# Edge flags and turned one-hots made by VectorE from broadcast destination rows; ScalarE fetches a third tile of rows in pass two as well

### What is the reference?

```python
# layer 0: mean and maximum over the incoming edges
agg_sum = segment_sum(x[src], dst, n)
hp      = relu(x @ W_pool + b_pool)
agg_max = segment_max(hp[src], dst, n)
...  # linear layers, batch norm, leaky relu
x = layernorm(x + layer0)
# layer 1: attention over the edges
E     = edge_attr @ We + be
score = exp(clip((K[src] * Q[dst] / sqrt(12) * E).sum(over a head), -5, 5))
out   = segment_sum(V[src] * score, dst) / (segment_sum(score, dst) + 1e-6)
x = layernorm(x + out)
```

### What does the change do?

Pass one: `dst` is loaded for two groups at a time, broadcast over 96 partitions (`near`, with one element ahead); VectorE compares each element with the one before it and writes the flag row `keepC` directly. The four flag matmuls and ScalarE's copy of them are gone. Pass two: `dst` is broadcast over 64 partitions (`near2`); VectorE compares it with each partition's node number (`slots`) and writes `stC`. The four turning matmuls and ScalarE's copy are gone. ScalarE issues the broadcast loads in both passes, and in pass two the loads of `edge_attr` that SyncE issued before. In pass two ScalarE also fetches the rows of a third tile in each 32 groups (in pass one it did so already), while SyncE fetches the rows of the other two with nothing else in between.

```diff
-            lends = 0 <= which <= 1 and 0 <= g < BODIES * SPAN and (g < T0 // BODY * SPAN or which < 2)
+            lends = which >= 0 and 0 <= g < BODIES * SPAN and (g < T0 // BODY * SPAN or which < 2)
...
+        def load_ends_pair(eng, i, r, before):
+            b, first = r // 2 % 2, (i * R + r) * GE
+            many = TAIL if isinstance(i, int) and i * R + r == FULL else 2 * GE
+            to = near if before else near2
+            eng.dma_start(to[:, b, 0:many + 1] if before else to[:, b, 0:many],
+                          dst[bass.ds(first - before, many + before)].rearrange("(a c) -> a c", a=1)
+                          .to_broadcast([D if before else W, many + before])).then_inc(s_row[b], 16)
...
 # SyncE, pass two
-            def body(i, steps):
-                for k in steps:
-                    if k % 2 == 0 and not (isinstance(i, int) and i * R + k < R):
-                        sp.wait_ge(s_T, freed(i, k + 1, R))
-                        load_pair(i, k)
-                    ...
-                    fetch_rows(sp, SP, side_row2, which, part * 8, part * 8 + 8, kv_table, side2, s_fetched2)
+            def tile(n, which):
+                ...
+                fetch_rows(sp, SP, side_row2, which, 0, P, kv_table, side2, s_fetched2)
...
 # ScalarE, pass one
-                    act.wait_ge(s_scan, freed(i, r, 2))
-                    act.copy(xeC[0:D, r % 2, :], bank[0][0:D, :])
-                    act.copy(keepC[:, r % 2, :], bank[1][0:D, :]).then_inc(s_xec, 1)
+                    act.wait_ge(s_hpT, freed(i, r, 2))
+                    act.copy(xeC[0:D, r % 2, :], bank[0][0:D, :]).then_inc(s_xec, 1)
...
+                        act.wait_ge(s_keep, ready(i, r - 1))
+                        load_ends_pair(act, i, r + 2, 1)
...
 # ScalarE, pass two
-                    act.wait_ge(s_T, ready(i, r))
-                    act.copy(stC[:, r % 2, :], bank[1][0:W, :]).then_inc(s_tc, 1)
...
+                    if r % 2 == 0 and 2 <= g <= FULL - 2:
+                        act.wait_ge(s_tc, ready(i, r - 1))
+                        load_ends_pair(act, i, r + 2, 0)
+                        act.wait_ge(s_Te, ready(i, r - 1))
+                        if g < FULL - 2:
+                            load_pair(act, i, r + 2)
...
+                    if 1 <= at <= 28:
+                        c0, c1 = ((at - 1) * 32) // 28, (at * 32) // 28
+                        if half == 0:
+                            fetch_rows(act, ACTE, side_row2, 2, c0 * 4, c0 * 4 + 4, kv_table, side2, s_fetched2)
+                        elif c1 > c0 + 1:
+                            fetch_rows(act, ACTE, side_row2, 2, c0 * 4 + 4, c1 * 4, kv_table, side2, s_fetched2)
...
                     if live(r):
                         window(r)
                         T_copy(r)
+                        next_loads(r)
+                    own_rows(r, 0)
                     if live(r - 2):
                         copy_indices(act, i, r - 2, s_kvg, s_idx2)
                         exp(r - 2)
+                    own_rows(r, 1)
...
 # VectorE
+                def same_node(r):
+                    at = r % 2 * GE
+                    dve.wait_ge(s_row[r // 2 % 2], row_done(i, r, (16, 0)))
+                    dve.wait_ge(s_scan, freed(i, r, 2))
+                    pair = near[:, r // 2 % 2, :]
+                    dve.tensor_tensor(keepC[:, r % 2, :], pair[:, at + 1:at + 1 + GE], pair[:, at:at + GE],
+                                      ALU.is_equal).then_inc(s_keep, 1)
...
+                def turned_one_hot(r):
+                    at = r % 2 * GE
+                    dve.wait_ge(s_row[r // 2 % 2], row_done(i, r, (16 * TURNS + 16, 16 * TURNS)))
+                    dve.wait_ge(s_EQ, freed(i, r, 2))
+                    dve.tensor_scalar(stC[:, r % 2, :], near2[:, r // 2 % 2, at:at + GE],
+                                      slots[:, bass.ds(i * R + r, 1)], 1.0, ALU.is_equal, ALU.mult).then_inc(s_tc, 1)
...
 # TensorE, pass one
-                    for j in range(J):
-                        last = pe.matmul(bank[1][0:D, j:GE:J],
-                                         keep[:, bass.ds(i * R + r, 1), j].to_broadcast([P, D]), identb[:, :],
-                                         start=True, stop=True)
...
 # TensorE, pass two
-                    for j in range(J):
-                        last = pe.matmul(bank[1][0:W, j * P:(j + 1) * P], S[:, r % R, j, :], ident[:, :], start=True,
-                                         stop=True)
-                    last.then_inc(s_T, 1)
...
-                        last = pe.matmul(bank[4 + b][:, j * D:(j + 1) * D], stC[:, b, j * P:(j + 1) * P],
+                        last = pe.matmul(bank[4 + b][:, j * D:(j + 1) * D], stC[:, b, j:GE:J],
                                          qwin[:, b, :], start=True, stop=True)
```

More of the change, by code:

```diff
@@ L96, in build @@
         rel = sb("rel", [P, NG, 2, J])
-        keep = sb("keep", [P, NG, J], BF16)
+        small = sb("small", [P, 2 * NG])
+        row_no = sb("row_no", [W, 1])
         base_i = sb("base_i", [1, NG], I32)
@@ L124, in build @@
         ident = sb("ident", [P, P])
-        identb = sb("identb", [P, P], BF16)
         first_row = sb("first_row", [P, P])
@@ L151, in build @@
         shs = sb("shs", [D, 1])
-        small = keep[:, :, :].rearrange("p g j -> p (g j)").bitcast(F32)
+        slots = small[0:W, 400:400 + NG]
+        near = flat[0:D, NG * J:NG * J + 2 * (2 * GE + 4)].rearrange("p (b c) -> p b c", b=2).bitcast(I32)
+        near2 = flat[0:W, 6592:6592 + 4 * GE].rearrange("p (b c) -> p b c", b=2).bitcast(I32)
         lnst = small[:, 0:K7 * 6].rearrange("p (k c) -> p k c", k=K7)
@@ L221, in build @@
         s_x1T, s_x1c, s_kv, s_kvD, s_kvA = sem("s_x1T"), sem("s_x1c"), sem("s_kv"), sem("s_kvD"), sem("s_kvA")
-        s_idx2, s_S2, s_T, s_tc, s_EQ = sem("s_idx2"), sem("s_S2"), sem("s_T"), sem("s_tc"), sem("s_EQ")
+        s_idx2, s_S2, s_tc, s_EQ = sem("s_idx2"), sem("s_S2"), sem("s_tc"), sem("s_EQ")
+        s_keep, s_row = sem("s_keep"), [sem("s_row0"), sem("s_row1")]
         s_p1, s_p2, s_p3, s_clip, s_exp = sem("s_p1"), sem("s_p2"), sem("s_p3"), sem("s_clip"), sem("s_exp")
@@ L231, in build @@
         s_hp, s_hpc = sem("s_hp"), sem("s_hpc")
-        s_ends2, s_used2, s_edge2, s_kqv, s_kqvc, s_mask = (
-            sem("s_ends2"), sem("s_used2"), sem("s_edge2"), sem("s_kqv"), sem("s_kqvc"),
+        s_ends2, s_edge2, s_mask = (
+            sem("s_ends2"), sem("s_edge2"),
             sem("s_mask"))
@@ L283, in body_turn, with row_done, load_pair @@
             return (i + r // R) // BODY * BODY if isinstance(i, int) else i + r // SPAN * BODY
+        def load_ends_pair(eng, i, r, before):
[5 more added lines that the diff above has]
+                          .to_broadcast([D if before else W, many + before])).then_inc(s_row[b], 16)
+        def row_done(i, r, whole):
+            return landed(i, r, 16) + whole[r // 2 % 2]
+        ea_v = edge_attr[0:FULL * GE, :].rearrange("(g p j) c -> p g (j c)", p=P, j=J)
+        def load_pair(eng, i, r):
+            eng.dma_start(ea[:, r % R:r % R + 2, :, :].rearrange("p g j c -> p g (j c)"),
+                          ea_v[:, bass.ds(i * R + r, 2), :]).then_inc(s_ea[r % R // 2], 16)
         def fetch_number(eng, row, which, group, done):
@@ L383, in _ @@
             sp.wait_ge(s_zero, 1)
+            sp.wait_ge(s_rel, 1)
+            sp.dma_start(near[:, 0, 0:1], dst[0:1].rearrange("(a c) -> a c", a=1).to_broadcast([D, 1])).then_inc(s_row[0], 16)
+            sp.dma_start(near[:, 0, 1:2 * GE + 1], dst[0:2 * GE].rearrange("(a c) -> a c", a=1).to_broadcast([D, 2 * GE])
+                         ).then_inc(s_row[0], 16)
+            load_ends_pair(sp, 0, 2, 1)
             for i in range(NK):
@@ L432, in _ @@
                     load_ends(c, s_ends)
[L434 to L438, removed]
             sp.wait_ge(s_bn, 1)
@@ L442, in _ @@
             fetch_number(sp, side_row2, 1, SPAN - 1, s_number)
-            load_pair(0, 0)
-            load_pair(0, 2)
+            load_pair(sp, 0, 0)
+            load_pair(sp, 0, 2)
             def store_table(i, k0, k1):
@@ L486, in _ @@
-            sp.wait_ge(s_kvtab, 16 * (NK + 1))
[L487 to L500, removed]
@@ L503, in _ @@
[L503 to L511, removed]
+            def tile(n, which):
+                sp.wait_ge(s_number[which], n * 16 + (NUMBERED[which] + 16))
+                sp.sem_inc(s_tick, 1)
+                sp.wait_ge(s_spliced[which], n * BODY + SPLICED[which])
+                sp.sem_inc(s_tick, 1)
+                fetch_rows(sp, SP, side_row2, which, 0, P, kv_table, side2, s_fetched2)
@@ new lines, in _ @@
+            sp.wait_ge(s_kvtab, 16 * (NK + 1))
+            load_ends_pair(sp, 0, 0, 0)
+            load_ends_pair(sp, 0, 2, 0)
+            with sp.Fori(0, BODIES - 1) as n:
+                tile(n, 0)
+                fetch_number(sp, side_row2, 0, n * SPAN + (SPAN + SPAN // 2 - 1), s_number)
+                tile(n, 1)
```

(88 more changed lines are left out.)

### What did one profiled run look like?

The page is one execution under the profiler, slowest core; times in us unless marked ns, Lnnn a source line. Parts: engine busy times, 40 slices in busy tenths (PEclk is TensorE's granted clock), DMA queues, the critical chain, the costliest instruction groups (busy, mean ns, idle before and its releaser), DMA issues.

```text
span 4141.6 us, 125732 instructions
## 1 busy us (share of the span) xinstructions
PE 3824.6 (92%) x30300; PEld 3326.7 (80%) x30300; DVE 2289.2 (55%) x5932; ACT 1495.4 (36%) x4259; POOL 3019.7 (73%) x3185
## 2 busy tenths in 40 slices
PE   7989998999899899899799999999999999999998
PEld 6777787787787787787688888888888888888887
DVE  6555555555455455555645555555555555555676
ACT  3333333333333333333433333333333333333344
POOL 7777777777777777777367777677777777777776
PEclk9999999999999999999799999999999999999999
DMA  3222222222222212221144444444444444444444
GB/s 95 42 42 43 43 43 42 43 43 42 43 42 43 43 42 42 43 42 41 52 113 118 122 118 115 113 115 119 119 120 118 115 115 119 118 115 117 119 131 110
DMA packets 227529, 337.67 MB, mean 82 GB/s; under 512 B 89357, under 2 KB 175672, under 8 KB 226824
## 3 DMA queue, kind: packets, MB, share of 16 engines
q0 software_dynamic: 126688, 233.82, 23.1%
q1 hardware_dynamic: 95736, 96.07, 7.8%
q10 hardware_dynamic: 4400, 0.55, 0.1%
HBM read 322.97 MB, written 7.22 MB: 80 GB/s over the span
## 4 chain that ended last, share of the span: by engine, by line
SPq 30%; PE 29%; issue 21%; POOL 12%; DMA 4%; DVE 2%; ACTq 1%; ACT 1%; DVEq 0%; POOLq 0%
SPq L296 19%; POOL kvg L567 11%; SPq L292 9%; PE bank L1358 6%; PE bank L1369 5%; PE bank L1401 4%; PE bank L1418 4%; PE bank L1360 3%; DMA kvg<-in_x_dram,idx 2%; PE bank L1410 2%; SPq L437 2%; PE bank L1519 1%; PE bank L1538 1%; PE bank L1555 1%; PE bank L1528 1%
## 5 line engine op out<-in xcount | busy, mean ns | idle before, releaser
L567 POOL DMA_INDIRECT kvg<-kv_table,idx x1588 | 1503.6, 947 | 549.3 <-issue 418.1
L567 POOL DMA_INDIRECT kvg<-in_x_dram,idx x1577 | 1493.9, 947 | 497.4 <-issue 458.0
L898 DVE TENSOR_TENSOR_SCAN scan<-keepC,scan,bank 96x512 f32<-96x512 bf16 x403 | 514.1, 1276 | 457.0 <-PE bank L1369 425.0
L1358 PE MATMUL bank<-ident,kvg 128*96 128x128 f32 x3224 | 455.3, 287 | 147.7 <-DMA kvg<-in_x_dram,idx 67.3
L1188 DVE COPY qwin<-bank 64x96 f32<-64x96 f32 x403 | 100.6, 250 | 805.8 <-PE bank L1555 678.9
L1418 PEld LDWEIGHTS bank<-S,scanE 128*96 128x96 f32 x3224 | 339.0, 168 | 249.7 <-issue 239.2
L1358 PEld LDWEIGHTS bank<-ident,kvg 128*96 128x96 f32 x3224 | 393.9, 174 | 174.1 <-DMA kvg<-in_x_dram,idx 86.5
L654 ACT COPY scanE<-bank 128x384 f32<-128x384 f32 x403 | 192.7, 478 | 855.1 <-PE bank L1410 687.2
L1519 PE MATMUL bank<-ident,S 128*64 128x128 f32 x3224 | 469.7, 292 | 13.7 <-DVE S L881 13.5
L1538 PE MATMUL bank<-qwin,scan 64*128 64x96 f32 x3224 | 464.7, 285 | 0.0
L1369 PE MATMUL bank<-eaC,w_pool 97*96 97x512 f32 x806 | 447.8, 638 | 0.0
(11 more groups left out here) (172 smaller groups left out, 5193.6 us busy)
## 6 DMA issues: line engine op xcount, KB each, us to landing
ea<-in_edge_attr_dram SPq DMA_DIRECT2D x201, 384.0 KB
msg<-in_x_dram SPq DMA_DIRECT2D x3072, 0.4 KB
scanE<-kv_table SPq DMA_DIRECT2D x3072, 0.8 KB
kvg<-kv_table,idx POOLq DMA_INDIRECT x1588
kvg<-in_x_dram,idx POOLq DMA_INDIRECT x1577
msg<-in_x_dram ACTq DMA_DIRECT2D x1408, 0.4 KB
kv_table<-stage SPq DMA_DIRECT2D x6, 672.0 KB, 3.8
xN<-in_x_dram SPq DMA_DIRECT2D x6, 336.0 KB, 3.2
```

Of the source, the lines that this page charges most:

```text
L567: pool.indirect_dma_start(out=to[:, q, j, :], out_offset=None, in_=table, in_offset=bass.IndirectOffsetOnAxis(ap=idx[:, q, j:j + 1], axis= ...
L898: dve.tensor_tensor_scan(out=scan[:, r % 2, :], data0=keepC[:, r % 2, :], data1=bank[2 + r % 2][0:D, :], initial=scan[:, (r + 1) % 2, GE - ...
L1358: pe.matmul(bank[0][0:D, j:GE:J], xg[:, r % R, j, 0:D], ident[:, :], start=True, stop=True)
```

### What were the times without the change?

| | before |
|---|---|
| median of 3 runs | 4150.38 us (4140.52 to 4152.87) |
| the profiled execution: time, span | 4143.35 us, 4141.6 us |
| TensorE matmul busy | 3824.6 us (92%), 30300 instructions |
| GpSimd busy | 3019.7 us (73%), 3185 instructions |
| VectorE busy | 2289.2 us (55%) |
| ScalarE busy | 1495.4 us (36%) |
| mean granted TensorE clock | 0.949 of full speed |

### What happened to the run time?

Change in run time: +20.7%.

The changed kernel takes 5003.6 us (median of 4 runs, 4992.63 to 5019.93) against 4149.17 us: a ratio of 1.2066, 95% interval 1.2028 to 1.2105. It is a fifth slower.

What follows compares the result with a forecast made beforehand. GpSimd's gathers were taken to set the pace of both passes. Gains of 42 us (pass two waits), 15 (third tile) and 10 (pass one), less 2 at the start, gave -65 us: 4085 us, range 4050 to 4135.

Steps and rivals of the forecast that it cites:

- what they free is slack: Both passes: deleted TensorE matmuls, 117.8 us in 900 and 138.8 in 600, run behind GpSimd and count for little themselves.
- a second danger: A lower granted clock on a TensorE that idles more; no size given, slower in all 0.14.
- ScalarE's load: Pass two: ScalarE loses a 0.58 us copy, gains four rows, 1.58 us, and issues; step 4.3 to 4.6 us.
- today's 5.09: Pass two: the time in us of a group before the change, as the prediction took it.
- the way to a slower kernel: Pass two: ScalarE's issues and waits lift the step to 5.3 us, ending near 4230 us; slower in all 0.14.
- The wait for edge_attr: Pass two: TensorE's wait, 32.9 us in 600, mostly goes because loads are issued about two groups ahead.
- the 42 us: Pass two: gain near 42 us as GpSimd's waits fall from 64 to some 22 us.
- The third fetched tile: Pass two: takes about 12 gathers out, a gain of 15 us.
- GpSimd's waits halve: Pass one: loses half its waits of about 22 us, a gain of 10 us.

Runs made afterwards that it cites:

- the run without that edit: The changed kernel with the four turning matmuls of pass two put back as dead work: 5035.1 us.

### Why was the prediction wrong?

The forecast was 4085 us, 65 us faster; measured were 5003.6.

**The step that failed: "what they free is slack".** The prediction saw rightly that GpSimd's gathers set the pace of both passes and that TensorE, at 92% busy, did not. From that it took the deleted matmuls as harmless at worst. They were not idle weight: with them TensorE kept its higher clock. The main cause of the loss is that pass two runs from beginning to end at a granted clock of 0.50, 1.2 GHz, with TensorE 99% busy at 7.04 us a group, where it was 0.95 and 5.05 us: 1.99 us times 402 is 800 of the 854 us. That the matmuls do it was shown on the kernel before: with only its turning matmuls cut down it went from 4139.7 to 4945.3 us, with the clock at 0.50 throughout pass two. A lower clock was named in the prediction as a second danger, but without a price, and for a TensorE "that idles more"; it came with one that hardly idles at all. A price was to be had from the trace of the kernel before. At full clock its group repeats after 4.61 us, 0.93 of them for the turning, and its first score matmuls, at 0.50, take 2.02 us against 1.13. So a group without turning costs 3.68 us at full clock and some 6.6 at half (an estimate; 6.8 was measured), well over the 4.86 us in which GpSimd's gathers bring one. That the clock would not come back could not be read there.

**Why it stays down.** One variant of the changed kernel had the step in the weights (told further down) taken out and a lump of dense matmuls in the third group of pass two made four times as long, which raised the clock to 1.00 there; it took 4944.5 us. At 1.00 its lean group (one without the turning matmuls) took 3.73 us, less than GpSimd's 4.86, so TensorE ran ahead and had to wait. At the first wait, 1.53 us, the clock fell, and 2,700 us of nearly unbroken work at 1.2 GHz did not raise it. That the wait brought it down rests on this one event, and the kernel before came through one of 1.50 us at 1.00. That the lean mix does not raise the clock held in all four runs without the turning matmuls (0.50 from 2300 to 4800 us in each); why it does not, no run here shows.

In the kernel before it rises: TensorE came to pass two at 0.50 as well (2086 to 2090 us), and after 8 us of the mix with the turning matmuls in it stood at 1.00. The Trainium skill, "TensorE: Matmul & The Clock Gate", section "What's actually happening", says that the lower rate is the default and that activity releases the throttle. The lump of dense matmuls agrees (0.50 to 1.00 in the lump); a TensorE that the trace shows 99% busy for 2,800 us at 0.50 was not released by being busy, and there the measurement decides.

**What the prediction did not see at all: the stepped weights.** The new one-hot is laid out edge by edge, so the score matmuls load every fourth number. They take 2.18 us a group at half clock and 2.10 at full, where neighbouring numbers take 2.02 and 1.13. In the changed kernel, at half clock, this costs little: with the longer lump in both, 5019.6 us with the step and 4944.5 without. But it stands in the way of a repair: with the turning matmuls put back alone the clock rose and fell within each group and the kernel took 5035 us; with the layout mended as well it took 4309 us. Either fault alone holds pass two down; both have to go.

**ScalarE's load.** Its step was put at 4.3 to 4.6 us, under GpSimd's pace, and 5.3 us a group, over "today's 5.09", was named as the way to a slower kernel. Today's group was 5.05 us over the whole pass; 5.09 is that of the 600 us the rows were read from. In the changed kernel ScalarE's load can't be read, since TensorE at half clock hides it. With turning matmuls and layout mended, and the clock back at 0.91, a group took 5.32 us. TensorE then waited 53.6 us in 2000 for ScalarE's window copy and 35.0 us for VectorE's one-hot. That fits the danger, but the clock, still lower than before, VectorE's comparison (766 ns in that layout, 484 without it) and the longer gathers (0.975 us mean, before 0.946) have a share too; it was not separated, so that the figure named was met may be luck.

**The wait for edge_attr** did go away, as forecast: 32.9 us in 600 before, none after. Behind a slow TensorE it was worth nothing, and the 42 us that the prediction put on it did not show with the clock back at 0.91 either: GpSimd then waited 130.8 us in 2000 for messages, before 87.9 in 1900. The third fetched tile took 11 gathers out of pass two (1577, before 1588), close to the 12 forecast.

**Pass one** was forecast 10 us faster and is 47 us slower (its last running maximum starts at 2051.5 us, before at 2004.1). The forecast let GpSimd's waits halve; those for PSUM went from 15.5 to 20.5 us in 900. And it took the 0.944 us of a gather as fixed. The flag comparison reads both its inputs from SBUF, and gathers that start during it take up to 1.47 us; the mean rose to 0.981 us. With one input read from PSUM, the same comparison in 672 ns, the mean was 0.944 again and the pass 47.5 us shorter than in the run without that edit, 29 us shorter than in the changed kernel; 19 us over the kernel before stay unexplained. The Trainium skill, "SBUF — State Buffer", section "Who interferes with whom", says that a VectorE instruction with two SBUF inputs contends with a GpSimd instruction that reads SBUF. The trace agrees, with those numbers. The kernel before had no such pair of inputs in its large VectorE steps of pass one (one operand of each lies in PSUM), which was there to be read in its rows.

Two SBUF inputs are not the whole of it. In pass two VectorE's one-hot comparison reads one tensor from SBUF, and from 3000 to 3300 us of the changed kernel 15 of the 24 gathers that start during it take over 1.0 us, up to 1.20, and none of the other 142 does. No run here takes that apart.

### What carries over to other kernels?

Before taking matmuls from a TensorE that is not the bottleneck, work out what a group costs it at full and at half clock, and compare both with the pace of the engine that leads. If the lean group is shorter than the pace at full clock and longer than it at half clock, TensorE will have to wait, and once the clock falls TensorE itself becomes the bottleneck; whether the mix can then raise the clock is to be measured, not assumed. When an operand is made in another place, ask in which order the next reader takes it, and whether its maker has put two SBUF inputs beside the gathers.

### What did the runs show of the hardware that was not expected?

TensorE at a granted clock of 0.50 was busy 99% of 2,800 us without the clock rising. With the four turning matmuls of a group put back, and the weights without a step, it stood at 0.91. The same clock came through a pause of 1.5 us in the kernel before (1.00 throughout, TensorE idle for edge_attr from 3308.7 to 3310.2 us) and not through one of 1.53 us in the mix without the turning matmuls. The pause in the kernel before, and the clock in it:

```profile
3307.56 1.13 PE L1538 MATMUL bank<-qwin,scan 64*128 64x96 f32 x8
3310.19 0.53 PE L1512 MATMUL bank<-ident,ea 128*96 128x128 f32 x3 [1.50 <-DMA ea<-in_edge_attr_dram]
```

```profile
3309.40:3309.90 0.50, 0.00 (x0) 1.00 0.78 254
3309.90:3310.40 0.50, 0.21 (x2) 1.00 0.58 155
```

Loading weights with a step of four 4-byte numbers made eight matmuls of 128 weight columns take 2.10 us at full clock, where 1.13 us was the time without the step. The transposes of pass one read with the same step and take 0.66 us for four, so the step does not cost that in every kind of matmul; why, no run here shows.
